# First attention group opened by halves, with exchanged weight columns and one root for two norms

## The chip, the cores and the metric

The kernel runs on 8 cores of one Trainium2 chip: cores 0 to 3 are one die, 4 to 7 the other. The metric is the device time of the slowest core in microseconds; runs are given by their median. Cores 0 to 3 work on the first sequence of the batch, 4 to 7 on the second. Each core does the whole work of its sequence up to the last layer and then only its own quarter of the rows, so no core waits for another.

## The reference, cut to what matters

```python
x = L0_attn_u                                    # 2 x 1024 x 128
x = _layernorm(x + scan_block(x))                # selective scan, both directions, gated, projected
x = _layernorm(x + ffn(x))

def _layernorm(x, eps=1e-05):
    m = mean(x); v = var(x)
    return (x - m) / sqrt(v + eps)

def ffn(x):                                      # 4 layers, H=128, 16 heads, 4 key heads, head 64
    for l in range(4):
        h = x * rsqrt(mean(x * x) + 1e-5) * ln1_w[l]
        q, k, v = h @ wq[l], h @ wk[l], h @ wv[l]
        q = q * cos + rot_half(q) * sin          # rot_half: (-second half, first half) of a head
        k = k * cos + rot_half(k) * sin
        x = clip(x + (softmax(q @ k.T / 8 + causal) @ v) @ wo[l])
        h = x * rsqrt(mean(x * x) + 1e-5) * ln2_w[l]
        x = clip(x + moe(h))                     # 8 experts, top 2
```

The passage of this case is the end of the scan block, the first layer norm, the first RMS norm of layer 0 and the first keys and queries.

## The kernel before

The 1024 rows of a sequence are 8 tiles of 128. The scan block walks 16 units v (8 chunks, two directions) with VectorE, ScalarE, TensorE and GpSimd in turn. Its last four steps go by pairs of tiles from the middle outwards (tiles 3 and 4, then 2 and 5, 1 and 6, 0 and 7): gate, transpose, project, add to the rows (L1346), then `moments` (L1332 to L1334: mean and variance of each tile, every step waiting for the one before), a root on GpSimd (`root`, L813) and `normalise` (L1337).

After that every engine walks one list of slots, `for k in range(NS)`, each issuing in program order what `SLOTS[k]` says for it. A main unit is the attention of one head and one tile of 128 queries: scores on TensorE (L1877, L1878), masked maximum on VectorE (L1469), exponential on ScalarE (L1070), transposes (L1894), product with the values (L1917). `FIRST[0]` is the slot of unit 0. Beside the units stand side jobs, placed by hand in `POSITIONS` and, for layer 0, `POSITIONS_FIRST`, as slots relative to `FIRST[0]`. All side jobs use one PSUM bank, `side_bank`; a job is filled by TensorE in slot k and copied out, mostly by ScalarE, in slot k+1, and the next fill waits for that copy (semaphore `s_sf`). The side jobs that matter here:

- `norm` and `tr`: squares of four tiles, root, scale (L1385 to L1398), transposes (L1800), copy to `hT` and `h_hi` (L1004, L1006), and the rest `h_lo` (L1418). Every number that goes to the fast float format is split in a high and a low part, and a product is three products (`split_product`, L1786 to L1788).
- `qk_split`: the same split of a group's query and key weights, ScalarE (L1115, L1117) and VectorE (L1571, L1573).
- `qk`: keys or two query heads of one key group over 512 columns. TensorE fills the side bank, ScalarE copies it (L1028), SP sends four DMAs (L736) that exchange the halves of each head, VectorE multiplies with cosine (L651) and sine (L655), adds (L1441), ScalarE writes the high part (L1035), VectorE the low part (L1449 for keys, L1456 for queries). The three lags behind a `qk` position are the slots of cosine, high part and low part.
- `v`: values of two tiles (L1817). `x1`: selection of the rows that the core keeps for the end (L1810).

Before, the whole of group 0 (keys, both query pairs, over 512 columns) is finished ahead of unit 0, as are one values job, one selection and the product of a group 1 job.

Of the kernel before, what the change touches and what calls it, by code (L numbers as in the profile page):

```python
# [315 lines left out]
def build(nc, u_tok, u_feat, w_in, conv_w, w_scan_out, rope, rope_own, mask_own, select_own, w_attn, w_o, w_layer,  # L316
          w_gate_up, w_down, out):
    with ExitStack() as ctx:
# [95 lines left out]
        rb = cut(2, CW)  # L414

# [166 lines left out]

        s_swap = [sem("s_swap0"), sem("s_swap1")]
# [85 lines left out]

        def stream(l, w):  # L670

            return x_own if (l, w) == (LAST, 1) else x

        def clips_before(l, w, c):

            return NORM[l, w, c] - NCH
# [91 lines left out]
        def _(pool):  # L768
# [46 lines left out]

            pool.wait_ge(s_rlo, 1)
# [35 lines left out]
            for i in range(2, N_VAR):  # L852
                root(i, tiles_done(i % (NT // 2)))
# [23 lines left out]
        def _(act):  # L877
# [84 lines left out]

            for v in range(NV):
# [1086 lines left out]
```

## Time and profile before

| | us |
|---|---|
| three runs | 1361.35, 1362.31, 1367.13 |
| median | 1362.31 |
| profiled execution | 1367.49 |
| its span, slowest core (6) | 1365.8 |
| spans of cores 0 to 3 | 1358.3, 1354.2, 1356.4, 1356.1 |
| spans of cores 4 to 7 | 1363.9, 1359.6, 1365.8, 1363.1 |
| busy on core 6: TensorE, VectorE, ScalarE, GpSimd | 1244.5, 955.5, 984.2, 123.8 |

The page is of core 6. Its busy shares are means over stages with different limits; the passage from scan to attention is under 30 us of the span and hardly shows in them. In a timeline a row is: start, duration, engine, line, operation, what it writes and reads, count, and in brackets the idle time before it with what ended it.

### The profile page before, as it was taken

The page shows a single profiled execution, that of the slowest core. Times are in us where ns is not written, and L with a number is a line of the kernel's source. Part 1 is how long each engine was busy: PE and PEld are TensorE (multiplying, and loading weights), DVE is VectorE, ACT ScalarE, POOL GpSimd, SP SyncE. Part 2 cuts the span into 40 slices and gives each one's busy share as a digit, 9 for nine tenths or more (in the row PEclk, how much of TensorE's full clock was granted, in tenths as well). Part 3 has the DMA queues.
Part 4 walks back from the last instruction along what each step waited for, and adds up shares of the span by engine and source line. Part 5 has one row for each costly group of instructions (what it writes and reads, how often), then busy time and mean ns, then how long its engine had stood idle before and what let it go on. Part 6 is the DMA issues. An engine that isn't in the chain of part 4 may idle for free.

```text
span 1365.8 us, 25404 instructions; the slowest of 8 cores (1354.2 to 1365.8 us)
## 1 busy us (share of the span) xinstructions
PE 1244.5 (91%) x8163; PEld 988.4 (72%) x8163; DVE 955.5 (70%) x2345; ACT 984.2 (72%) x2453; POOL 123.8 (9%) x136
## 2 busy tenths in 40 slices
PE   8895999999999988989999999899999999988987
PEld 4763777777778866677777788667777778876766
DVE  6676888876644698897675367898876644557844
ACT  4643888878775778888787567888878874657854
POOL 2341000000002220000000032100000001220001
PEclk9785789999999999999999999999999999989997
DMA  4002121101001231110010013221101001121101
GB/s 128 2 1 90 46 56 45 31 20 30 13 18 43 64 99 43 48 46 18 19 29 10 29 55 88 64 56 45 27 20 24 24 13 44 49 75 39 44 12 28
DMA packets 36225, 55.85 MB, mean 41 GB/s; under 512 B 7808, under 2 KB 17024, under 8 KB 35584
## 3 DMA queue, kind: packets, MB, share of 16 engines
q1 hardware_dynamic: 36096, 54.23, 14.7%
q8 instruction: 69, 1.13, 0.3%
q14 instruction: 60, 0.49, 0.1%
HBM read 32.05 MB, written 0.13 MB: 24 GB/s over the span
## 4 chain that ended last, share of the span: by engine, by line
PE 58%; DVE 17%; issue 15%; ACT 7%; DMA 1%; SPq 1%; POOL 1%; ACTq 0%; DVEq 0%; POOLq 0%
PE ps_o L1917 13%; PE ps_t L1894 10%; PE ps_s L1877 7%; PE ps_s L1878 5%; PE ps_t L1952 4%; PE ps_s L1786 3%; ACT arena L1070 3%; PE ps_s L1788 3%; PE ps_s L1787 3%; DVE ps_s L1469 3%; PE ps_o L1844 2%; DVE qs L1456 2%; DVE arena L1189 2%; DVE arena L655 1%; DVE arena L1441 1%
## 5 line engine op out<-in xcount | busy, mean ns | idle before, releaser
L1469 DVE CUSTOM_DVE_ANT_0 ps_s<-ps_s,masks 128x1024 f32<-128x1024 f32 (+7 forms) x416 | 320.6, 783 | 93.0 <-PE ps_s L1878 91.9
L1047 ACT ACTIVATE arena<-ps_t 128x512 f32<-128x512 f32 (+3 forms) x624 | 294.4, 516 | 108.0 <-PE ps_t L1894 107.2
L1070 ACT ACTIVATE arena<-ps_s,negmax 128x1024 f32<-128x1024 f32 (+7 forms) x416 | 321.8, 774 | 39.0 <-DVE negmax L1469 36.2
L1894 PE MATMUL ps_t<-ident,arena 128*128 128x128 f32 x1920 | 284.4, 277 | 8.0 <-ACT arena L1047 3.6
L1877 PE MATMUL ps_s<-k_hi,qs 128*128 128x512 f32 (+2 forms) x624 | 243.8, 394 | 24.8 <-ACT arena L1070 20.4
L1894 PEld LDWEIGHTS ps_t<-ident,arena 128*128 128x128 f32 x1920 | 223.8, 142 | 52.2 <-issue 30.0
L1917 PE MATMUL ps_o<-arena 128*64 128x256 f32 x1920 | 232.1, 387 | 5.5 <-issue 5.2
L1878 PE MATMUL ps_s<-k_lo,qs 128*128 128x512 f32 (+2 forms) x624 | 215.0, 354 | 0.0
L1917 PEld LDWEIGHTS ps_o<-arena 128*64 128x64 f32 x1920 | 132.3, 137 | 77.9 <-issue 23.0
L1877 PEld LDWEIGHTS ps_s<-k_hi,qs 128*128 128x128 f32 x624 | 119.9, 192 | 71.0 <-issue 49.9
L1506 DVE TENSOR_TENSOR arena<-arena,ps_s 128x512 f32<-128x512 f32 (+1 forms) x112 | 72.4, 647 | 97.1 <-ACT arena L1084 92.9
L1878 PEld LDWEIGHTS ps_s<-k_lo,qs 128*128 128x128 f32 x624 | 120.2, 193 | 12.5
L864 POOL TENSOR_TENSOR x<-x,arena 128x512 f32<-128x512 f32 x48 | 62.8, 1308 | 644.6 <-ACT arena L1098 644.6
L1084 ACT ACTIVATE arena<-ps_s 128x512 f32<-128x512 f32 (+1 forms) x112 | 63.3, 570 | 61.8 <-PE ps_s L1788 61.5
L1786 PE MATMUL ps_s<-h_hi,wg_hi 128*128 128x512 f32 (+1 forms) x224 | 92.1, 411 | 16.0 <-DVE wg_lo L1580 9.0
L1952 PEld LDWEIGHTS ps_t<-arena 128*128 128x128 f32 x832 | 101.1, 192 | 5.1 <-DVE arena L1506 1.2
L1952 PE MATMUL ps_t<-arena 128*128 128x128 f32 x832 | 102.6, 276 | 0.2
L1493 DVE TENSOR_TENSOR arena<-ps_o,r_out 128x256 f32<-128x256 f32 x104 | 44.0, 423 | 75.2 <-PE ps_o L1917 58.4
L1098 ACT ACTIVATE arena<-ps_t,comb 128x128 f32<-128x128 f32 x208 | 59.7, 368 | 48.1 <-PE ps_t L1952 48.1
L1070 ACT ACTIVATION_READ_ACCUMULATOR arena<-ps_s,negmax 128x1 f32 x416 | 93.1, 224 | 0.0
L1788 PE MATMUL ps_s<-h_hi,wg_lo 128*128 128x512 f32 (+1 forms) x224 | 86.4, 386 | 0.0
L1787 PE MATMUL ps_s<-h_lo,wg_hi 128*128 128x512 f32 (+1 forms) x224 | 86.3, 385 | 0.0
(216 smaller groups left out, 1770.8 us busy)
## 6 DMA issues: line engine op xcount, KB each, us to landing
arena<-arena SPq DMA_DIRECT2D x328, 64.0 KB, 2.0
arena<-w_gate_up SPq DMA_DIRECT2D x56, 256.0 KB, 2.6
wqkv<-w_attn SPq DMA_DIRECT2D x28, 192.0 KB, 2.4
arena<-w_down SPq DMA_DIRECT2D x4, 1024.0 KB, 5.9
wo<-w_o SPq DMA_DIRECT2D x28, 128.0 KB, 2.1
wlay<-w_layer SPq DMA_DIRECT2D x4, 133.0 KB, 4.6
hT<-u_feat SPq DMA_DIRECT2D x2, 256.0 KB, 4.4
x<-u_tok SPq DMA_DIRECT2D x1, 512.0 KB, 6.4
```

The source lines that it names most:

```text
L1047: act.activation(prob_t[:, quad, p, hh, k0:k1, :], ps_t[:, ch % 2, 0:(k1 - k0) * P].rearrange("p (k n) -> p k n", n=P), ACT.Copy).then_inc ...
L1070: act.activation(prob[:, n % R_PROB, 0:w], scores_of(n, 0, w), ACT.Exp, scale=-1.0, bias=negmax[:, n % R_ROW:n % R_ROW + 1], accum_out=row ...
L1469: dve.tensor_tensor_reduce(out=scores_of(n, 0, w), in0=scores_of(n, 0, w), in1=mask, scale=1.0, scalar=3e38, op0=ALU.add, op1=ALU.min, acc ...
L1506: dve.tensor_tensor(a_t[:, yi % 2, fh, 0:n], sg[:, m % 2, 0:n], bank(m % 2 * 2 + 1)[:, 0:n], ALU.mult)\
L1786: pe.matmul(dst, w_hi, hi, start=True, stop=False)
L1787: pe.matmul(dst, w_hi, lo, start=False, stop=False)
L1788: return pe.matmul(dst, w_lo, hi, start=False, stop=True)
L1877: pe.matmul(dst, q, k_hi[:, g, k0 * P:k0 * P + w], start=True, stop=False)
L1878: ins = pe.matmul(dst, q, k_lo[:, g, k0 * P:k0 * P + w], start=False, stop=True)
L1894: ins = pe.transpose(ps_t[:, ch % 2, k % CT * P:(k % CT + 1) * P], prob[:, n % R_PROB, k * P:(k + 1) * P], ident[:, :])
L1917: ins = pe.matmul(head_rows(j)[hh * HD:(hh + 1) * HD], v_all[:, kt, g * HD:(g + 1) * HD], prob_t[:, j % 2, :, hh, kt, :], start=(kt == 0), ...
L1952: ins = pe.matmul(bank(4 + yi % 2)[:, t * P:(t + 1) * P], a_t[:, yi % 2, fh, t * P:(t + 1) * P], wd[:, e, fh * P:(fh + 1) * P], start=(fh ...
```

## The change

- The weight split of group 0 moves into the scan (units 8 and 10), and two more copies of its weights are made there with the halves of each head exchanged (`exchange`, into `wg_hi` and `wg_lo`, 384 columns).
- `moments` does both tiles' statistics, then both aggregates. For the first four tiles it adds a second variance, `both_var = var * (1 + EPS) + EPS * EPS`, of which one root gives layer norm and the following RMS norm together. GpSimd takes it just before the ordinary root of the pair (`root_both`).
- VectorE writes the four tiles normalised with that root to `hn` first; TensorE transposes them into banks 6 and 7; ScalarE makes `h_hi` by halves of 256 columns and only later `hT`; VectorE normalises tile pairs 0 and 1, makes `h_lo` by halves, then normalises pairs 2 and 3.
- Keys and queries of group 0 for these 512 columns are six pieces of 256 columns: two split products each (plain and exchanged weights) into two banks, VectorE reads both from PSUM with cosine and sine. No side bank, no copy, no DMA. `OPENING` gives the slots of the pieces' products, rotation, high part and low part. Pieces 3 to 5 have their last steps behind unit 0's.
- `POSITIONS_FIRST`: the other side jobs of slots -26 to 14 are placed anew. `x1` 1, `v` 1 and the first job of group 1 now stand behind unit 0; the second weight split moves from -13 to -2, the third from 0 to 6, `norm` and `tr` of the second half from 6 and 10 to 8 and 12.

```diff
+OPENING = [(-5, -6, -6, -3), (-5, -4, -4, -2), (-4, -4, -3, -2), (-3, -3, -1, 0), (-1, 1, 1, 2), (-1, 1, 2, 2)]
+PIECE_BANKS = [(0, 1), (2, 3), (4, 5), (7, 6), (4, 5), (7, 6)]
-    ("qk_split", 0): -57, ("norm", 0, 0): -30, ("x1", 1): -26, ("tr", 0, 0): -20,
-    ("qk", 0, 0, 0): (-13, 2, 5, 6), ("qk_split", 1): -13, ("qk", 0, 2, 0): (-10, 1, 2, 6),
-    ("qk", 0, 1, 0): (-9, 3, 4, 5), ("v", 1): -8, ("qk", 1, 1, 0): (-1, 3, 5, 6), ("qk_split", 2): 0,
-    ("qk", 1, 0, 0): (2, 1, 5, 6), ("v", 0): 3, ("qk", 1, 2, 0): (5, 2, 3, 6), ("x1", 0): 6,
-    ("qk", 2, 0, 0): (7, 1, 7, 9), ("qk", 2, 1, 0): (15, 1, 7, 8), ("qk", 2, 2, 0): (18, 3, 6, 9),
...
+    ('qk_split', 1): -2,
+    ('v', 0): 3,
+    ('v', 1): 5,
+    ('qk', 1, 1, 0): (7, 3, 4, 5),
+    ('qk_split', 2): 6,
+    ('qk', 1, 0, 0): (8, 1, 4, 5),
+    ('norm', 0, 1): 8,
+    ('x1', 0): 9,
+    ('qk', 1, 2, 0): (11, 2, 4, 5),
+    ('tr', 0, 1): 12,
+    ('x1', 1): 14,
+    ('qk', 2, 0, 0): (13, 1, 4, 5),
...
+            def root_both(p):
+                t = CT - 1 - p
+                pool.wait_ge(s_var, NT // 2 + p + 1)
+                pool.tensor_tensor(both_rstd[:, t:t + 1], both_var[:, t:t + 1], neg_half[:, t:t + 1], ALU.pow)\
+                    .then_inc(s_pow1, 1)
...
+                if v == 8:
+                    qk_high(0)
+                if v == 9:
+                    act.wait_ge(s_qhi, 1)
+                    exchange(0, s_swhi)
+                if v == 10:
+                    act.wait_ge(s_qlo, 1)
+                    exchange(1, s_swlo)
...
+                t = CT - 1 - p
+                dve.wait_ge(s_pow1, p + 1)
+                dve.tensor_scalar(hn[:, t, :], x[:, t, :], mean_var[:, t, 0:1], both_rstd[:, t:t + 1],
+                                  ALU.subtract, ALU.mult).then_inc(s_oh1, 1)
...
+            normalise_pair(0)
+            normalise_pair(1)
+            open_low(0)
+            open_low(1)
+            dve.wait_ge(s_ohl, 2)
+            dve.sem_inc(s_hl, 1)
+            normalise_pair(2)
+            normalise_pair(3)
+            def piece_rotate(i):
+                what, cols = PIECES[i][0], piece_cols(i)
+                plain, other = (bank(b)[:, 0:HW] for b in PIECE_BANKS[i])
+                dve.wait_ge(s_op, 2 * i + 1)
+                dve.tensor_tensor(piece_ra[what][:, cols], plain, cos_t[:, cols], ALU.mult).then_inc(s_vs, 1)
+                dve.wait_ge(s_op, 2 * i + 2)
+                dve.tensor_tensor(piece_rb[what][:, cols], other, sin_t[:, cols], ALU.mult).then_inc(s_vs, 1)
+                vs[0] += 2
+                dve.wait_ge(s_vs, vs[0])
+                dve.tensor_tensor(piece_ra[what][:, cols], piece_ra[what][:, cols], piece_rb[what][:, cols], ALU.add)\
+                    .then_inc(s_orot, 1)
...
+            def piece_products(i):
+                if half:
+                    pe.wait_ge(*((s_hh, 1), (s_orot, 3), (s_orot, 4))[what])
+                pe.wait_ge(s_ohl, 2 if what == 0 and half else half + 1)
+                for b, (w_hi, w_lo) in zip(PIECE_BANKS[i], ((wqk_hi, wqk_lo), (wg_hi, wg_lo))):
+                    split_product(bank(b)[:, 0:HW], w_hi[:, 0, col:col + P], w_lo[:, 0, col:col + P],
+                                  h_hi[:, cols], h_lo[:, cols]).then_inc(s_op, 1)
...
+                    if (l, g) == (0, 0) and nk <= CT:
+                        pe.wait_ge(s_olo, PIECES.index((1 + p, qt * P // HW)) + 1)
```

## Rows read from the trace of the kernel before

**Rows 1.** The page: its span line, and the clock by 40 equal slices

```profile
span 1365.8 us, 25404 instructions; the slowest of 8 cores (1354.2 to 1365.8 us)
...
PEclk9785789999999999999999999999999999989997
```

**Rows 2.** Busy time by stretch, core 6: us, PE, PEld, DVE, ACT, POOL, clock, DMA

```profile
112.80:119.70 6.90, 3.18 (x13) 2.54 (x13) 3.18 (x14) 2.04 (x5) 1.01 (x1) 0.50 0.47 177
119.70:136.30 16.60, 8.68 (x17) 4.52 (x17) 9.96 (x16) 6.63 (x12) 0.00 (x0) 0.50 0.25 61
```

**Rows 3.** Chain that ended last, 98 to 137 us: start, duration, what

```profile
123.86 1.97 DMA arena<-arena
```

**Rows 4.** Timeline of VectorE, the last pair of tiles

```profile
109.00 0.42 DVE L1346 TENSOR_TENSOR x<-ps_s,x 128x256 f32<-128x256 f32 x1
...
110.54 0.17 DVE L1334 TENSOR_SCALAR var<-mean_var 128x2 f32<-128x2 f32 x1
```

**Rows 5.** Timeline of GpSimd, the last root of the layer norm

```profile
110.79 0.72 POOL L813 TENSOR_TENSOR rstd<-var,neg_half 128x2 f32<-128x2 f32 x1 [0.92 <-DVE var L1334]
```

**Rows 6.** Timeline of VectorE: pitch of 256 wide operations, query low parts

```profile
98.57 0.42 DVE L1266 TENSOR_TENSOR arena<-arena,ps_t 128x256 f32<-128x256 f32 x1 [0.78 <-PE ps_o L1748]
...
98.90 0.42 DVE L1272 TENSOR_TENSOR hn<-ps_o,arena 128x256 f32<-128x256 f32 x1
...
99.36 0.43 DVE L1284 TENSOR_TENSOR arena<-arena,hn 128x256 f32<-128x256 f32 x1
...
133.38 2.81 DVE L1456 TENSOR_TENSOR qs<-arena,qs 64x512 fp32r<-64x512 f32 x4
```

**Rows 7.** Timeline of TensorE: first product, score pitch, a selection

```profile
119.69 0.77 PE L1786 MATMUL ps_o<-h_hi,wqk_hi 128*128 128x512 f32 x1 [2.17 <-DVE h_lo L1418]
...
136.84 0.41 PE L1877 MATMUL ps_s<-k_hi,qs 128*128 128x256 f32 x1
...
137.06 0.41 PE L1878 MATMUL ps_s<-k_lo,qs 128*128 128x256 f32 x1
...
146.80 1.36 PE L1810 MATMUL ps_o<-x,select 128*128 128x128 f32 x8 [1.23 <-ACT arena L1028]
```

**Rows 8.** Timeline of VectorE, core 6: maxima 0, 4, 20, 36, one cosine

```profile
137.08 0.43 DVE L1469 CUSTOM_DVE_ANT_0 ps_s<-ps_s,masks 128x256 f32<-128x256 f32 x1 [0.89 <-PE ps_s L1878]
...
138.69 0.68 DVE L651 TENSOR_TENSOR arena<-arena,cos_t 128x512 f32<-128x512 f32 x1
...
142.28 0.69 DVE L1469 CUSTOM_DVE_ANT_0 ps_s<-ps_s,masks 128x512 f32<-128x512 f32 x1
...
170.20 0.43 DVE L1469 CUSTOM_DVE_ANT_0 ps_s<-ps_s,masks 128x256 f32<-128x256 f32 x1
...
191.59 0.70 DVE L1469 CUSTOM_DVE_ANT_0 ps_s<-ps_s,masks 128x512 f32<-128x512 f32 x1 [0.29 <-PE ps_s L1878]
```

**Rows 9.** Timeline of VectorE, core 0: maxima 4, 20 and 36

```profile
137.31 0.70 DVE L1469 CUSTOM_DVE_ANT_0 ps_s<-ps_s,masks 128x512 f32<-128x512 f32 x1 [0.60 <-PE ps_s L1878]
...
165.27 0.43 DVE L1469 CUSTOM_DVE_ANT_0 ps_s<-ps_s,masks 128x256 f32<-128x256 f32 x1
...
185.74 0.73 DVE L1469 CUSTOM_DVE_ANT_0 ps_s<-ps_s,masks 128x512 f32<-128x512 f32 x1
```

**Rows 10.** Timeline of all engines in scan units 9 to 11

```profile
78.81 1.14 ACT L969 ACTIVATE arena<-ps_s,arena 128x128 f32<-128x128 f32 x4 [1.26 <-PE ps_s L1724]
...
78.97 1.08 DVE L1284 TENSOR_TENSOR arena<-arena,hn 128x256 f32<-128x256 f32 x1
...
81.31 0.42 DVE L1266 TENSOR_TENSOR arena<-arena,ps_t 128x256 f32<-128x256 f32 x1 [0.64 <-PE ps_o L1748]
```

**Rows 11.** Timeline of ScalarE: a copy of 256 columns from PSUM

```profile
140.13 0.38 ACT L1047 ACTIVATE arena<-ps_t 128x256 f32<-128x256 f32 x1
```

**Rows 12.** Busy time by stretch, slots 4 to 20: core 6, then core 0

```profile
142.20:170.20 28.00, 25.60 (x152) 19.67 (x151) 23.81 (x72) 23.54 (x67) 1.38 (x1) 0.81 0.15 35
...
137.30:165.30 28.00, 23.75 (x152) 18.25 (x151) 23.89 (x72) 23.64 (x67) 1.38 (x1) 0.94 0.13 32
```

More of the change, by code:

```diff
@@ L668, in high_parts, with piece_col, piece_cols, piece_highs @@
                     for h, rows in enumerate((top, bottom)) for pair in range(2)]
+        swapped = [w[:, 0, 0:WQKV].rearrange("p (h a d) -> p h a d", a=2, d=ROT) for w in (wg_hi, wg_lo)]
+        straight = [w[:, 0, :].rearrange("p (h a d) -> p h a d", a=2, d=ROT) for w in (wqk_hi, wqk_lo)]
+        def piece_col(i):
+            what = PIECES[i][0]
+            return QW if what == 0 else (what - 1) * P
+        def piece_cols(i):
+            half = PIECES[i][1]
+            return slice(half * HW, (half + 1) * HW)
+        def piece_highs(i):
+            what, cols = PIECES[i][0], piece_cols(i)
+            if what == 0:
+                return [(k_hi[:, 0, cols], slice(0, P))]
+            return [(qs[rows, 0, 2 * (what - 1) + h, cols], rows) for h, rows in enumerate((slice(0, HD), slice(HD, P)))]
         def stream(l, w):
@@ L674, in clips_before @@
         def clips_before(l, w, c):
[L676 removed]
+            return NORM[l, w, c] - (NCH - 1)
         N_RV = 13
@@ L961, in tile_squares, with qk_high, exchange @@
                 ins.then_inc(s_ssq, 1)
+            def qk_high(i):
+                act.wait_ge(s_wqkv[i % 2], 16 * (i // 2 + 1))
+                done = [ev for ev in ITEMS if qkv_of(ev) == i - 2]
+                if done:
+                    act.wait_ge(s_side, SIDE[done[-1]] + 1)
+                elif i == 2:
+                    act.wait_ge(s_op, 2 * len(PIECES))
+                act.activation(wqk_hi[:, i % 2, 0:QW], wqkv[:, i % 2, 0:QW], ACT.Copy)
+                act.activation(wqk_hi[:, i % 2, QW:], wqkv[:, i % 2, QW:], ACT.Copy, scale=-HD ** -0.5).then_inc(s_qhi, 1)
+            def exchange(part, signal):
+                for a in range(2):
+                    ins = act.activation(swapped[part][:, :, a, :], straight[part][:, :, 1 - a, :].bitcast(F32), ACT.Copy)
+                ins.then_inc(signal, 1)
             for v in range(NV):
@@ L1130, in _, with open_halves, open_copies, piece_high @@
             ins.then_inc(s_mask, 1)
+            def open_halves(half):
+                cols = slice(half * HW, (half + 1) * HW)
+                src = bank(7 - half)[:, 0:HW]
+                act.wait_ge(s_wl[0], 16)
+                act.wait_ge(s_otr[half], 1)
+                act.activation(h_hi[:, cols], src, ACT.Copy, scale=wlay[:, 0, 0:1]).then_inc(s_ohh[half], 1)
+            def open_copies():
+                act.wait_ge(s_ohl, 2)
+                for half in range(2):
+                    cols = slice(half * HW, (half + 1) * HW)
+                    ins = act.activation(hT[:, cols], bank(7 - half)[:, 0:HW], ACT.Copy, scale=wlay[:, 0, 0:1])
+                ins.then_inc(s_hh, 1)
+            def piece_high(i):
+                act.wait_ge(s_orot, i + 1)
+                what, half = PIECES[i]
+                for dst, rows in piece_highs(i):
+                    ins = act.activation(dst, piece_ra[what][rows, piece_cols(i)], ACT.Copy)
+                ins.then_inc(s_ohi, 1)
+            for half in (1, 0):
+                open_halves(half)
+            open_copies()
             for k in range(NS):
@@ L1788, in split_product @@
                 return pe.matmul(dst, w_lo, hi, start=False, stop=True)
+            for half in (1, 0):
+                for t in (2 * half + 1, 2 * half):
+                    pe.wait_ge(s_oh1, CT - t)
+                    ins = pe.transpose(bank(7 - half)[:, t % 2 * P:(t % 2 + 1) * P], hn[:, t, :], ident[:, :])
+                ins.then_inc(s_otr[half], 1)
+            def piece_products(i):
+                what, half = PIECES[i]
+                cols, col = piece_cols(i), piece_col(i)
+                if i == 0:
+                    pe.wait_ge(s_swhi, 1)
+                    pe.wait_ge(s_swlo, 1)
+                if half:
[4 more added lines that the diff above has]
+                                  h_hi[:, cols], h_lo[:, cols]).then_inc(s_op, 1)
             def fill_side(ev):
```

124 lines of the change are left out of this document (98 added, 26 removed).

## The prediction

> **What bounds the kernel now.** I read the page first: one profiled execution of 1367.49 us, its span 1365.8 us on core 6 [rows 1]. The change touches the passage from the scan to the first attention group of layer 0, so I looked there with the busy times by stretch, the chain and the timelines of single engines. Between 112.8 and 136.3 us no engine is full: TensorE is busy 3.2 of 6.9 us and then 8.7 of 16.6 us, VectorE 3.2 and 10.0, ScalarE 2.0 and 6.6, at a granted clock of 0.50 [rows 2]. This passage is bound by latency: root, scale, transpose, split, product, copy, a half swap by DMA (1.97 us in flight [rows 3] after three issues), rotation, split. The first scores run just ahead of VectorE's first maximum, at 137.08 us [rows 8]. Call the maximum of unit n "slot n": slot 4 is at 142.28 and slot 20 at 170.20 us [rows 8]. From slot 4 to 20 the load is different: VectorE 23.8, ScalarE 23.5, TensorE 25.6 of 28.0 us at a clock of 0.81 [rows 12]. Core 0 takes the same 28.0 us for these slots (137.31 to 165.27 [rows 9]) at a clock of 0.94 with TensorE busy only 23.8 [rows 12]. A faster TensorE buys nothing there, so the limit is VectorE with ScalarE, and what the change moves behind slot 4 costs what it costs VectorE. From slot 20 on both kernels have the same order, so the gain at slot 20 is the gain at the end.
>
> **Weights split inside the scan.** The first split of query and key weights (0.7 us of ScalarE, 0.62 of VectorE) and the exchanged copies (4 of ScalarE, 192 columns each, taken as 0.36 us each) move to units 8 to 10 of the scan. In each unit ScalarE gets at most 0.75 us where it sits idle for 1.26 us or more (78.81 [rows 10], the tighter of its two units in turn). VectorE's 0.62 us stand ahead of one decay product, where it next sits idle 0.64 us for TensorE (81.31 [rows 10]). The cover is just enough on core 6: 0, and 0.6 us if it fails.
> A VectorE operation with two SBUF inputs can stretch: the addition of L1284 takes 1.08 us at 78.97 [rows 10] where GpSimd multiplies, against 0.43 at 99.36 [rows 6]. The Trainium skill has the rule for it (SBUF — State Buffer, section "SBUF: two separate sides"): VectorE and GpSimd share one port pair, locked for a whole instruction. By that rule, this trace agreeing, the split would cost 0.66 us more if it met GpSimd, and so would the new normalisations if they used that pair; the sum holds neither.
>
> **From the last variance to the first products.** Before, the last pair's variance is written at 110.71 us [rows 4]. The statistics of a pair now go two by two: two dependent waits fewer and one small operation more, 1.54 us (109.00 to 110.54 [rows 4]) becoming about 1.38; the third pair waits for TensorE anyway, so 0.3 us in all: 110.4. Gone from the path are the second normalisation pass (squares, variance, a second root and scale), the selection products and the 512 wide copies. In their place: root 0.72 [rows 5] to 111.2; one tile normalised, 0.34 to 111.55; one transpose about 0.5 to 112.05; high part of 256 columns on ScalarE, 0.4 (a copy of that width takes 0.38 [rows 11]) to 112.5; low part 0.44 to 112.95; products at 113.1, 6.6 us before the 119.69 of now [rows 7]. GpSimd roots a pair twice now, 1.4 us in pairs that come every 1.45: the last root is not queued. Bounds: 112.6 (no queue, clock still high) and 114.5 (roots queue once, 0.7, and VectorE is behind).
>
> **The opening by halves.** A piece is 6 products of 256 columns at 0.22 us (136.84 to 137.06 [rows 7]), 1.3 us, so four pieces end by 118.6, twice TensorE's old work but not the bound. VectorE normalises the four remaining tiles till 114.4, then does per piece two products 0.34 apart and a dependent sum 0.46 later (98.57, 98.90, 99.36 [rows 6]): 1.14 us. No DMA and no ScalarE copy stands in this. Low parts: key 0.34; queries two of 64 partitions, whose 512 columns take 0.70 each (four in 2.81 [rows 6]), so 0.87. In program order: three rotations with 0.3 of waiting for products, 118.1; key low 0.34 and the fourth rotation, 119.6; two query lows, 121.35; second weight split 0.62, 122.0. TensorE's sixth piece waits for the fourth rotation and runs to 121.05 ahead of the scores, so the first scores stand at 121.1 and slot 0 at 122.0 against 137.08: **15.1 us earlier**. Behind the wait of the fifth and sixth piece all scores queue on TensorE; it ends before VectorE is free, so it costs nothing unless VectorE gets faster.
> Slots 0 to 3 now carry four maxima 1.6, one key low 0.34, two rotations 2.3 and two query lows 1.75: 6.0 us on VectorE, slot 4 at 128.0 against 142.28 [rows 8], **14.3 us earlier**. Bounds: 12 (each of the 10 hand-overs to ScalarE or TensorE costs 0.2 more) and 15.5 (a clock that rises early takes the product waits away).
>
> **What is given back.** Before, VectorE had done by slot 4 what now comes after it: for the group 1 items cosine twice (0.68 at 138.69 [rows 8], 0.61 without what it overlaps with its neighbour), one sine and sum 1.4, the third weight split 0.62: 3.25 us. ScalarE's moved work (four copies, a weight split) is 2.4, TensorE's (four products for values, a selection of 1.36 us as at 146.80 [rows 7], two key or query products) is 4.3 at a clock of 0.81. VectorE's is taken: it has 4.2 us idle of 28.0 now, so the lower bound is 0, and the upper is 7.5: the side bank is now filled in slots 7 to 9 and 11 to 15 in a row, each fill waiting for the copy of the last behind an exponential. Now such a wait costs TensorE 1.23 us once (146.80 [rows 7]), and VectorE nothing. Swaps have 5 us from copy to rotation and need 4.4. I take 3.25 and 1.0 for new waits. SP's queue only gets lighter: the load of the third group's weights stays behind the loads of the experts (its wait is met by then), the next one waits for the second weight split at about 122 with no swap queued behind it before slot 8, and the four swaps per item of group 0 are gone.
> **Sum:** 14.3 - 4.3 = 10.0 us. The profiled execution would be 1367.5 - 10.0 = 1357.5, its span 1355.8. It lies 5.2 us above the median of 1362.31, so the median becomes **1352.3** (0.7%).
>
> **Rivals.**
> (1) The idle time in slots 4 to 20 takes up most of what is moved in, or the start comes at its early bound: gain 12 to 14, time 1349.3. For it: 4.2 us of VectorE idle; against it: most of that idle is waiting in places that stay. Chance 0.13.
> (2) The single side bank becomes the pacemaker of slots 7 to 15: ten side jobs in 16 slots, each behind ScalarE. Eight hand-overs at 0.5 on top of the sum: gain 5 to 7, time 1356.5. For it: the wait at 146.80 is of this kind [rows 7]; against it: units 12 to 15 have one key tile each and are short. Chance 0.17.
> (3) The change does not do what it says: products or rotations of the halves wait for something else (the exchanged weights, bank reuse), so that slot 0 moves by 5 and the give-back stays 4.3: gain 1, time 1361. Nothing in the trace speaks for it. Chance 0.06.
> (4) **Slower:** the lower clock of 0.81, which ends by about 205 us (sixth digit of the clock line, 34 us a slice [rows 1]), lasts longer because TensorE's work is now without its pause. Its price is from slots 20 to 36, where core 6 at 0.81 needs 21.4 us (170.20 to 191.59 [rows 8]) and core 0 at a higher clock 20.5 (165.27 to 185.74 [rows 9]): 0.045 us per us. It decides from 230 us more of it: at 500 us more, 1374. For it: it is there in the scan and again after; against it: it ends in the middle of dense work. Chance 0.04.
>
> **How the numbers follow.** Forecast 0.60 (its own range 1349.5 to 1355), rivals 0.13, 0.17, 0.06, 0.04. The range leaves out rivals 3 and 4 and the edge of 2: 1348 to 1358. A measurement of this kernel tells 0.5% (6.8 us) from no change, so faster means below 1355.5: the forecast 0.58, rival 1 0.13, a third of rival 2, together 0.77. Within 0.5%: 0.18. Slower: 0.05.
>
> **What would show it.** After: first scores near 121 and slot 0 near 122 on core 6; slot 4 near 128; slots 4 to 20 in 32 us in place of 28; slot 20 near 160. No DMA swap before slot 7; VectorE above 80% busy from 114 to 128. Scan end unmoved: the last variance at 110.4 plus or minus 0.6. Wrong if slots 4 to 20 take over 35 us, if TensorE waits for ScalarE's copies of the side bank in most of slots 7 to 15, or if the clock row stays at 0.81 past 210 us.

## The result, and the profile after

The changed kernel takes 1354.03 us (median of six runs, 1351.61 to 1356.2) against 1362.38 of the kernel before (six runs beside it): ratio 0.9935, 95% interval 0.9918 to 0.9953. Its profiled execution took 1355.79 us; its slowest core is now core 5, the others end 4 to 7 us earlier. Ratios here and below leave out the executions in which a whole die ran over 1% longer at a lower clock. The two lines are the page's span and clock:

```profile
span 1354.1 us, 25469 instructions; the slowest of 8 cores (1346.9 to 1354.1 us)
...
PEclk9898899999999999999999999999999999989998
```

The clock line answers to that of [rows 1]: the low digits of the scan's end are gone, because core 6 of before ran its scan at a lower clock (such a core has 0.81 from 70 to 100 us in a repeat, another beside it 0.94). In most profiles some cores do and some don't (in this one none does, in one of the experiments all do), and they reach the last variance up to 7 us apart. So from here on I keep apart the cores whose mean clock is above 0.97 ("clean cores") and those below ("slowed cores"), and count from the start of the last variance (the last write of `var`). Slowed cores decide most times: in 12 of the 16 comparable executions of the changed kernel of which every core is known, and in 40 of 41 of the kernel before, the slowest core is a slowed one.

VectorE of core 0 in the opening, which answers to [rows 4, 5 and 9] (start, duration, what; in brackets what it waited for):

```profile
104.05 0.16 DVE L1476 TENSOR_SCALAR var<-mean_var 128x2 f32<-128x2 f32 x1
104.12 1.27 DVE L1496 TENSOR_SCALAR hn<-x,mean_var,both_rstd 128x128 f32<-128x128 f32 x4
105.31 1.11 DVE L1479 TENSOR_SCALAR x<-x,mean_var,rstd 128x128 f32<-128x128 f32 x4
106.38 0.88 DVE L1508 SCALAR_TENSOR_TENSOR h_lo<-ps_o,wlay,h_hi 128x256 fp32r<-128x256 f32 x2
107.41 1.11 DVE L1479 TENSOR_SCALAR x<-x,mean_var,rstd 128x128 f32<-128x128 f32 x4
108.44 0.42 DVE L1525 TENSOR_TENSOR arena<-ps_s,cos_t 128x256 f32<-128x256 f32 x1
...
113.39 1.74 DVE L1543 TENSOR_TENSOR qs<-arena,qs 64x256 fp32r<-64x256 f32 x4
115.16 0.43 DVE L1428 TENSOR_TENSOR wqk_lo<-wqkv,wqk_hi 128x256 fp32r<-128x256 f32 x1
...
115.70 0.42 DVE L1661 CUSTOM_DVE_ANT_0 ps_s<-ps_s,masks 128x256 f32<-128x256 f32 x1
```

No idle time stands in front of any of these: the passage, which was a chain of waits, is now VectorE's own work from 104 to 115.7 us. Busy time by stretch, answering to [rows 2 and 12] (length, then PE, PEld, DVE, ACT, POOL, clock, DMA); first core 0, then core 5:

```profile
104.00:115.70 11.70, 8.88 (x48) 7.57 (x48) 11.22 (x35) 4.88 (x12) 1.37 (x3) 0.85 0.42 165
122.10:154.20 32.10, 27.17 (x170) 20.60 (x169) 26.94 (x78) 26.41 (x75) 1.01 (x1) 0.96 0.20 48
```
```profile
121.70:157.00 35.30, 30.06 (x166) 23.50 (x165) 26.93 (x77) 26.86 (x75) 1.01 (x1) 0.84 0.18 44
142.00:150.00 8.00, 7.85 (x40) 6.04 (x38) 5.55 (x13) 5.15 (x15) 0.00 (x0) 0.72 0.17 40
```

On core 0 slots 4 to 20 take 32.1 us (28.0 before). On core 5 they take 35.3 with the same VectorE work (26.9 us). Where the difference comes from shows in VectorE's waits on core 5 (what, for whom: us in total, times, longest):

```profile
DVE ps_s L1661 <- PE ps_s L2091: 3.6, 4, 1.9
DVE arena L704 <- DMA arena<-arena: 1.8, 1, 1.8
DVE wqk_lo L1428 <- ACT wqk_hi L1050: 1.8, 2, 1.1
```

The second line is the sine rotation of the second group 1 item, at 136.91 us. It waits for its half swap. What stands behind it on VectorE and ScalarE comes later too, and TensorE pauses 2.54 us for ScalarE's high part of the second norm, against 1.43 us on core 4, which has no late swap:

```profile
140.61 0.79 PE L1973 MATMUL ps_o<-h_hi,wqk_hi 128*128 128x512 f32 x1 [2.54 <-ACT h_hi L1108]
```
```profile
139.56 0.50 PE L1973 MATMUL ps_o<-h_hi,wqk_hi 128*128 128x512 f32 x1 [1.43 <-ACT h_hi L1108]
```

Then the granted clock falls (0.72 of the 2.4 GHz level from 142 to 150, a mixture of both levels; 1.00 there on core 4), and VectorE waits 1.94 us for the scores of its maximum at 147.84 us. Cores 2 and 5 of this profile have both, the late swap and the fall. The half swaps on core 5, and the DMA queues in the us in which the late one flew:

```profile
DMA to landing us min/median/max: 1.9/2.0/3.8
```
```profile
q1 hardware_dynamic: 59, 0.07, 28.6%
q8 instruction: 1, 0.02, 9.1%
```

The queue named "instruction" moved one packet of 0.02 MB in that us; 9.1% of 16 engines is 1.46 us of one of them. Where this packet fell among the swaps (cores 2, 5 and 7 here, core 6 of a repeat) one landed at 3.0 to 3.9 us; where it came after them (cores 3, 4 and 6 here, core 5 of the repeat) all landed by 2.0. The Trainium skill describes such a packet (Runtime: NRT & Kernel Launch, section "Instruction fetch mechanics": each engine fills its instruction store in blocks of 16 KiB by a DMA queue of its own, the cost "mostly hidden"). The size agrees; the cost here was not hidden, 1.8 us behind one half swap.

### The profile page after: what moved, and what is told of

Its sections match the earlier page's. It is cut to its first block, busy times and chain, and to the rows that moved or that the text cites. A ratio compares the mean times of both kernels' runs of the same rounds, so it can differ in the third digit from the quotient of the medians.

```text
span 1354.1 us, 25469 instructions; the slowest of 8 cores (1346.9 to 1354.1 us)
## 1 busy us (share of the span) xinstructions
PE 1236.7 (91%) x8190; PEld 984.3 (73%) x8190; DVE 952.4 (70%) x2358; ACT 984.4 (73%) x2461; POOL 125.5 (9%) x139
## 4 chain that ended last, share of the span: by engine, by line
PE 58%; DVE 16%; issue 15%; ACT 8%; DMA 1%; SPq 1%; POOL 1%; ACTq 0%; DVEq 0%; POOLq 0%
PE ps_o L2134 12%; PE ps_t L2109 10%; PE ps_s L2090 7%; PE ps_s L2091 5%; PE ps_t L2169 5%; PE ps_s L1973 3%; PE ps_s L1974 3%; PE ps_s L1975 3%; ACT arena L1175 3%; DVE ps_s L1661 2%; PE ps_o L2053 2%; DVE arena L1312 2%; DVE arena L704 1%; DVE qs L1648 1%; DVE arena L1633 1%
## 5 line engine op out<-in xcount | busy, mean ns | idle before, releaser
L2090 PE MATMUL ps_s<-k_hi,qs 128*128 128x512 f32 (+2 forms) x624 | 243.6, 394 | 20.4 <-ACT arena L1175 18.4
L2109 PEld LDWEIGHTS ps_t<-ident,arena 128*128 128x128 f32 x1920 | 223.0, 141 | 52.2 <-issue 31.7
L2091 PEld LDWEIGHTS ps_s<-k_lo,qs 128*128 128x128 f32 x624 | 119.5, 191 | 12.8
L1973 PE MATMUL ps_s<-h_hi,wg_hi 128*128 128x512 f32 (+1 forms) x226 | 94.3, 417 | 15.6 <-DVE wg_lo L1763 8.6
L1203 ACT ACTIVATE arena<-ps_t,comb 128x128 f32<-128x128 f32 x208 | 59.6, 367 | 48.6 <-PE ps_t L2169 48.6
```

The lines of the kernel that those rows point to most:

```text
L1973: pe.matmul(dst, w_hi, hi, start=True, stop=False)
L2090: pe.matmul(dst, q, k_hi[:, g, k0 * P:k0 * P + w], start=True, stop=False)
L2091: ins = pe.matmul(dst, q, k_lo[:, g, k0 * P:k0 * P + w], start=False, stop=True)
L2109: ins = pe.transpose(ps_t[:, ch % 2, k % CT * P:(k % CT + 1) * P], prob[:, n % R_PROB, k * P:(k + 1) * P], ident[:, :])
```

## The experiments

Slots in us from the start of the last variance, from the timelines of clean cores where nothing else is said (one number where they agree to 0.1):

| kernel | slot 0 | slot 4 | slot 20 | slots 4 to 20 |
|---|---|---|---|---|
| before (6 cores, two profiles) | 26.5 to 27.5 | 31.7 to 33.3 | 58.8 to 61.2 | 27.0 to 28.0 |
| changed (14 cores, three profiles) | 11.6 to 11.9 | 17.6 to 18.1 | 49.6 to 53.6 | 32.0 to 35.8 |
| before, slowed (10 cores, two profiles) | 26.5 | 31.6 to 31.7 | 59.5 to 59.7 | 27.9 |
| changed, slowed (10 cores, two profiles) | 11.7 to 11.9 | 17.7 to 18.3 | 51.5 to 51.6 | 33.2 to 33.9 |
| two roots | 16.0 to 16.1 | 21.9 to 22.5 | 53.9 | 31.4 to 32.0 |
| whole columns | 15.6 | 22.7 | 55.8 | 33.1 |
| both of these undone | 19.8 | 26.9 | 58.2 to 58.4 | 31.3 to 31.5 |
| pairs first | 12.8 | 18.8 | 52.2 | 33.4 |
| pieces first (6 cores) | 16.1 to 16.3 | 20.4 to 20.8 | 51.7 to 54.8 | 31.2 to 34.0 |
| before, side jobs moved | 27.1 to 27.3 | 30.8 to 31.2 | 62.0 to 62.4 | 31.2 |
| before, side jobs moved, slowed (6 cores) | 27.2 to 27.9 | 31.6 to 32.2 | 65.1 to 65.4 | 33.0 to 33.5 |
| selections later, slowed (8 cores) | 11.7 to 11.9 | 17.7 to 18.3 | 49.8 to 50.9 | 31.5 to 33.3 |
| norm later (6 cores) | 11.7 to 11.9 | 17.6 to 18.3 | 48.9 to 51.4 | 31.1 to 33.2 |
| low parts later | 11.1 to 11.3 | 17.3 to 17.4 | 46.9 to 49.9 | 29.5 to 32.6 |

**The changed kernel again, twice.** Nothing edited.

> The changed kernel once more, nothing edited: it says what repeats. On the undisturbed cores of its first profile slot 0 (the maximum of unit 0) stood at 115.6 to 116.9 us, slot 4 at 122, slot 20 at 154.2, slot 36 at 174.7 and the last unit at 1301 us. My theory: the gain at slot 20 (11.1 us against the kernel before on core 0) is the gain at the end, and the 2 to 4 us that are missing at the end are TensorE's clock, which dips at other places in each execution. Then the dips to 0.83 to 0.95 that two or three cores showed at 470 to 490 and 830 to 850 us sit elsewhere or on other cores, and the span of the slowest core lies anywhere from 1350 to 1355. Rival: the loss is tied to the new order and repeats at the same places on most cores, with a span of 1354.

> The changed kernel, nothing edited, beside the others on this chip. It repeats +11.7 (slot 0), +17.7 to 18.0 (slot 4) from the start of the last variance, and slots 4 to 20 in 32.0 to 32.7 us on undisturbed cores, 1191 to 1196 us from slot 20 to the end; the ratio to the kernel before is 0.993 to 0.995. Rival: the earlier figures were one chip's; slots 4 to 20 differ by over 1 us.

On clean cores slots 0 and 4 stand where they stood in the first profile, and the ratio of the second repeat is 0.9938 (0.9916 to 0.996); for the first there is none. The span of the first repeat was 1357.5 us, outside the 1350 to 1355 that I had, as six of its cores were slowed ones. On clean cores slots 4 to 20 spread to 35.8, which my expectation had not: in the second repeat cores 6 and 4, with swaps landing at 3.9 and 3.4 us, take 35.8 and 34.1, cores 5 and 7, with none over 2.0, take 32.2 and 32.1. From slot 20 to the end it is 1191.8 to 1194.4 us.

The slowed cores of the repeats are what the prediction was about, since it was worked out on such a core. Core 4 of the first repeat:

```profile
110.68 0.16 DVE L1476 TENSOR_SCALAR var<-mean_var 128x2 f32<-128x2 f32 x1
...
122.57 0.42 DVE L1661 CUSTOM_DVE_ANT_0 ps_s<-ps_s,masks 128x256 f32<-128x256 f32 x1
...
128.66 0.70 DVE L1661 CUSTOM_DVE_ANT_0 ps_s<-ps_s,masks 128x512 f32<-128x512 f32 x1
...
162.25 0.42 DVE L1661 CUSTOM_DVE_ANT_0 ps_s<-ps_s,masks 128x256 f32<-128x256 f32 x1
```
```profile
128.66:162.25 33.59, 30.38 (x170) 23.11 (x169) 27.02 (x78) 26.72 (x75) 1.01 (x1) 0.80 0.19 46
```

At this clock TensorE is the fullest engine (30.4 of 33.6 us; 25.6 of 28.0 before [rows 12]), and slots 4 to 20 take 5.6 us more than before, where clean cores give back about 4. So a slowed core gains 8.1 us at slot 20 (59.6 to 51.6), a clean one without a late swap about 10. From slot 20 to the end slowed cores take 1191.5 to 1195.6 us before (mean 1193.8) and 1192.9 to 1196.2 now (mean 1194.2): there nothing is lost.

**One root undone.** The chain of two norms is put in front of the opening (the edit is shortened here):

```diff
-    if i >= NT // 2: root_both(i - NT // 2)
+ root_own()                      # behind all roots, for tiles 0 to 3
+ for p in range(NT // 2): normalise_pair(p)
+ ... squares of tiles 0 to 3; both_var = ssq / DM + EPS
+ dve.wait_ge(s_pow1, 1);  hn[:, t, :] = x[:, t, :] * both_rstd[:, t]
```

> The changed kernel with the chain of two norms put back in front of the opening: all eight tiles normalised, squares of tiles 0 to 3, a second variance, a second root, then the scale, tile by tile; exchanged weights, halves and the later order stay. From the last variance to the end of the last scaled tile the kernel before needed 4.34 us to the start of the scale (110.71 to 115.59 less 0.54 for the weight split between), and four tiles take 1.1, against 1.2 now: products 4.2 us later than 106.65. Four normalisations of 0.28 no longer stand between the low parts and the first rotation, so slot 0 comes 3.2 to 3.6 us later. By my theory slot 20 and the end shift by the same 3.4 (time 1357.5). Rival: idle time in slots 4 to 20 takes up part of a later start, and slot 20 shifts by 1.5 or less (time 1355).

Slot 0 comes 4.3 us later (16.0 against 11.7), I had 3.2 to 3.6: the first rotation now idles 0.84 us for its products, which I had left out. The root's round trip alone is the 1.12 us of idle time here:

```profile
107.25 0.17 DVE L1510 TENSOR_SCALAR both_var<-ssq 128x4 f32<-128x4 f32 x1
108.54 0.90 DVE L1514 TENSOR_TENSOR hn<-x,both_rstd 128x128 f32<-128x128 f32 x4 [1.12 <-POOL both_rstd L889]
...
112.33 0.43 DVE L1525 TENSOR_TENSOR arena<-ps_s,cos_t 128x256 f32<-128x256 f32 x1 [0.84 <-PE ps_s L1975]
```

The start shifts what follows: slot 20 is 3.7 to 4.2 us behind the changed kernel's cores without a late swap, so idle time does not take a later start up. The ratio to before is 0.9968 (0.9939 to 0.9996): faster than before still, on the slow side of the changed kernel's, with overlapping intervals.

**Halves undone.**

```diff
-HW = CW // 2
-PIECES = [(what, half) for half in range(2) for what in range(3)]
+HW = CW
+PIECES = [(what, 0) for what in range(3)]
-PIECE_BANKS = [(0, 1), (2, 3), (4, 5), (7, 6), (4, 5), (7, 6)]
+PIECE_BANKS = [(0, 1), (2, 3), (4, 5)]
+OPENING = [(-5, -6, -6, -3), (-5, -4, -4, -2), (-4, -1, 0, 1)]
```

> The changed kernel without the halves: each of key and two queries is one piece of 512 columns (three pieces in bank pairs 0-1, 2-3, 4-5), all four transposes in one bank, one high and one low part; exchanged weights and one root stay. Product groups take 6 x 0.43 us at the half clock instead of 6 x 0.21. The first query's products end at 112.4, its rotation, high part (0.55) and two low parts of 0.70 end at 115.8: slot 0 at 116.8 to 117.3, 1.3 us later than in the changed kernel, but only one query's low part (1.4 us) stands behind it, so slot 4 shifts by no more than 1 us either way, slot 20 and the end too (time 1354 plus or minus 1). Rival: the halves are what brings the start forward, and slot 4 comes 3 us or more later (time 1357).

I was wrong here: slot 0 is 3.9 us later, not 1.3, and slot 4 4.6 to 5.1 us. About 1.6 us of the 3.9 is the third rotation, which I had placed ahead of slot 0 (scores ready at 118.0, maximum at 119.60). But also VectorE now waits for TensorE inside each rotation, and the low part of the query waits 0.73 us for ScalarE:

```profile
109.20 0.69 DVE L1523 TENSOR_TENSOR arena<-ps_s,cos_t 128x512 f32<-128x512 f32 x1 [0.61 <-PE ps_s L1972]
110.41 0.69 DVE L1525 TENSOR_TENSOR arena<-ps_s,sin_t 128x512 f32<-128x512 f32 x1 [0.52 <-PE ps_s L1972]
...
112.97 0.69 DVE L1525 TENSOR_TENSOR arena<-ps_s,sin_t 128x512 f32<-128x512 f32 x1 [0.54 <-PE ps_s L1972]
...
115.72 1.39 DVE L1541 TENSOR_TENSOR qs<-arena,qs 64x512 fp32r<-64x512 f32 x2 [0.73 <-ACT qs L1246]
```

TensorE, in turn, stands 4.08 us before the scores of unit 2, behind the second query's low part. With 256 columns TensorE, ScalarE and VectorE hand over twice as often and overlap, so the rival of this expectation was right. Ratio to before 0.9958 (0.9926 to 0.9989).

**Both undone.** Only exchanged weights and later side jobs are left.

> The changed kernel with pieces of 512 columns and with the chain of two norms: only the exchanged weight columns (no half swap by DMA, no copy out of the banks) and the later side jobs are left of the change. So far, from the start of the last variance: before 26.6, changed 11.7, two roots 16.0, whole columns 15.6. By my theory the parts add, as they stand one behind the other on the path: slot 0 at +19.9, so that the exchange with what else was moved is worth 6.7 us and the two others 4.3 and 3.9. Rival: the two share waits, slot 0 at +18 or less.

19.8 for 19.9: these two parts add. Of 14.9 us at slot 0 one root is worth 4.3 and the halves 3.9. The 6.8 us that are left belong to the exchange (no half swap, no copy out of the banks) together with all else that was moved away (selection, values, weight split). No run undoes the exchange alone; the side jobs moved alone, further down, bring slot 0 no earlier.

**The last four normalisations put back in front.**

```diff
-normalise_pair(0); normalise_pair(1)
-open_low(0); open_low(1)
-normalise_pair(2); normalise_pair(3)
+for p in range(NT // 2): normalise_pair(p)
+open_low(0); open_low(1)
```

> The changed kernel with one thing undone: VectorE normalises all eight tiles of x before the low parts of the halves, instead of four of them behind (1.12 us at 107.04). My theory: the low parts wait for nothing else, so the first products move from 106.65 to about 107.7; the first rotation, which now waits behind the four tiles and not for its products, moves by less: slot 0 0.5 to 1.0 us later, and the end by the same. Rival: the place is without effect, slot 0 within 0.2 us.

Slot 0 comes 1.1 us later, at +12.8: all four operations count, since the first rotation, which had stood behind them, now idles for its products:

```profile
106.00 2.13 DVE L1479 TENSOR_SCALAR x<-x,mean_var,rstd 128x128 f32<-128x128 f32 x8
108.05 0.87 DVE L1508 SCALAR_TENSOR_TENSOR h_lo<-ps_o,wlay,h_hi 128x256 fp32r<-128x256 f32 x2
109.76 0.42 DVE L1523 TENSOR_TENSOR arena<-ps_s,cos_t 128x256 f32<-128x256 f32 x1 [0.84 <-PE ps_s L1973]
```

Slots 4 to 20 take 33.4 us here with no swap late. On both clean cores TensorE's clock falls in them; on core 6:

```profile
142.22 0.50 PE L1971 MATMUL ps_o<-h_hi,wqk_hi 128*128 128x512 f32 x1 [1.42 <-ACT h_hi L1108]
```
```profile
142.00:147.00 5.00, 4.58 (x21) 4.17 (x21) 4.44 (x12) 2.87 (x11) 0.00 (x0) 0.66 0.29 66
```

The pause ahead of it is 1.42 us, as on the changed kernel's cores that keep their clock. The clean cores of the whole columns show the same (33.1 us, a clock of 0.78 to 0.80 from 142 to 150 us on core 4).

**All pieces ahead of slot 0.** `OPENING` with its last three rows (-3, -3, -1, -1), (-3, -2, -1, -1), (-3, -2, -1, -1).

> The changed kernel with all six pieces rotated and split ahead of the maximum of unit 0. Two rotations (2.3 us), the second key low part (0.34) and two query low parts (1.75) move ahead of slot 0: slot 0 at +16.1 from the last variance in place of +11.7. By my theory the start at slot 4 is the sum of VectorE's work, whichever side of slot 0 it stands on: slot 4 at +17.8 to 18.4 against +17.7 to 18.0. Rival: the work behind slot 0 fills waits that VectorE has there anyway, and slot 4 comes 1.5 us or more later, at +19.5 or over.

Slot 0 as expected, slot 4 not: +20.4 to 20.8, the rival's side. The same VectorE work costs 2.8 us more ahead of slot 0, since behind it it filled waits. Without it VectorE waits 2.78 us for the scores of unit 4:

```profile
125.09 0.70 DVE L1661 CUSTOM_DVE_ANT_0 ps_s<-ps_s,masks 128x512 f32<-128x512 f32 x1 [2.78 <-PE ps_s L2091]
```

Two of its clean cores wait 1.4 to 1.5 us for a swap. TensorE pauses 2.20 us behind it on core 4 and 2.16 on core 5. Core 4 keeps its clock and takes 32.4 us for slots 4 to 20; core 5 loses it (0.50 from 144 to 146 us) and takes 34.0.

**The give-back alone.** The kernel before with the positions of its side jobs as in the changed kernel (shortened):

```diff
-("x1", 1): -26, ("qk_split", 1): -13, ("v", 1): -8, ("qk", 1, 1, 0): (-1, 3, 5, 6), ("qk_split", 2): 0,
-("qk", 1, 0, 0): (2, 1, 5, 6), ("qk", 1, 2, 0): (5, 2, 3, 6), ("x1", 0): 6, ("qk", 2, 0, 0): (7, 1, 7, 9),
+("qk_split", 1): -2, ("v", 1): 5, ("qk_split", 2): 6, ("qk", 1, 1, 0): (7, 3, 4, 5), ("qk", 1, 0, 0): (8, 1, 4, 5),
+("norm", 0, 1): 8, ("x1", 0): 9, ("qk", 1, 2, 0): (11, 2, 4, 5), ("tr", 0, 1): 12, ("qk", 2, 0, 0): (13, 1, 4, 5), ("x1", 1): 14,
```

> The kernel before with nothing but the positions of its side jobs changed to those of the changed kernel (value, copy and group 1 items behind slot 3; second norm at 8). It prices the give-back alone. My sum says slots 4 to 20 take 32.1 us instead of 28.0, slot 0 moves by less than 1 us earlier, so slot 20 and the end come 3.3 to 4.1 us later than in the kernel before: time 1366. Rival (nothing is given back, the 32.1 us are the halves' own, or the idle time takes it): 28 to 29.5 us for slots 4 to 20, time 1362 to 1363.

Slots 4 to 20 take 31.2 in place of 27.0 to 28.0, at least 3.2 more, and slot 20 is at +62.2 in place of +59.9 in the mean. On slowed cores it is 33.0 to 33.5 in place of 27.9, 5.1 to 5.6 more, so nearly the whole give-back comes from the jobs there too. The expectation's 3.3 to 4.1 us at slot 20 missed both: 2.3 on clean cores, 5.4 to 5.8 on slowed ones. The changed kernel's further 0.8 us on clean cores come with its own opening. TensorE's clock in this stretch is 1.00 here and 0.96 on the changed kernel's core 0:

```profile
136.20:167.40 31.20, 26.10 (x170) 19.73 (x168) 26.95 (x77) 25.73 (x73) 1.01 (x1) 1.00 0.20 49
```

**What limits slots 4 to 20.** Two kernels take work away: `("x1", 0): 21, ("x1", 1): 22` for 9 and 14, and `("norm", 0, 1): 28, ("tr", 0, 1): 32` for 8 and 12.

> The changed kernel with its two selections of own rows (side jobs at slots 9 and 14, 1.36 us of TensorE and a copy by ScalarE each, nothing on VectorE) moved to slots 21 and 22. It tells what limits slots 4 to 20 (32.0 us in the changed kernel). By my theory VectorE does (27.0 of 32.7 us busy, its waits for TensorE 1.8 us in two places): the slots shrink by 0.5 us or less, and slots 20 to 36 stay at 20.5. By the rival (the single side bank is the pacemaker) two of ten fills go, with 1 to 1.4 us each: slots 4 to 20 take 29.5 to 30, and slots 20 to 36 grow by up to 1. At the end: same within 0.5 us, or 1 to 2 us faster.

> The changed kernel with the second norm (squares 0.86, variance 0.1, scale 0.6, low part 0.6: 2.2 us of VectorE; a transpose and two copies) moved from slots 8 and 12 to slots 28 and 32. By my theory (VectorE limits) slots 4 to 20 shrink from 32.0 to 29.8 or a little less, and slots 20 to 36, where VectorE is busy 18.6 of 20.5 us, grow from 20.5 to 21.5 to 22.7: together 0 to 1.2 us faster at slot 36 and at the end. Rival: slots 4 to 20 are limited by the hand-overs between engines; then both stretches change by less than 1 us.

Without the selections all eight cores were slowed ones, so they compare with the slowed cores of the changed kernel: 31.5 to 32.2 us for slots 4 to 20 on seven of them against 33.2 to 33.9, 1.6 us less in the mean (the eighth waits 1.25 us for a swap and takes 33.3). I had 0.5 or less, the side bank's rival 2 to 2.5. TensorE's busy time falls from 30.4 to 28.3 us. So at this clock the work of TensorE counts; whether as work or as fills of the side bank, this run can't tell, since it takes away both.

Without the norm's 2.2 us of VectorE the clean cores take 31.1 to 33.2 us, the two with no late swap 31.1 and 31.3 against 32.0 to 32.2: about 0.9 less, where I had 2.2. Its core 0:

```profile
122.00:153.30 31.30, 27.12 (x166) 20.21 (x165) 25.14 (x68) 25.49 (x73) 0.00 (x0) 0.96 0.21 49
153.30:177.80 24.50, 20.30 (x130) 15.95 (x131) 20.79 (x73) 18.87 (x62) 1.01 (x1) 0.93 0.22 54
```

VectorE's busy time falls from 26.9 to 25.1, the stretch by 0.8. Both kernels pay in slots 20 to 36: 23.4 to 24.9 us without the selections (20.8 to 21.4 on the changed kernel's slowed cores), 23.7 to 24.4 without the norm (20.5 on its clean cores). Both are still faster than before (0.9953 with 0.9936 to 0.9971, and 0.9958 with 0.9943 to 0.9973).

**The kernel before again.**

> The kernel before once more, nothing edited, for its stages on undisturbed cores. Cores 0 to 3 of its first profile: slot 0 130.6 to 131.7, slot 4 136.1 to 137.6, slot 20 163.2 to 165.5, from slot 20 to the product of expert half 96 in layer 3 1161.9 to 1164.0 us. My theory: that last stretch repeats at 1161 to 1164, and the changed kernel's 1163 to 1168 is longer by the stages in which TensorE restarts between layers. Rival: it spreads to 1168 here too, and the difference is chance.

From slot 20 to the end of the span before takes 1190.4 to 1193.3 us (six cores, mean 1191.9), the changed kernel 1191.8 to 1197.1 (ten cores of its first two profiles, mean 1194.3). The difference of means, 2.4 us, is spread. Between the first additions of expert results on GpSimd in neighbouring layers the means differ by 0.6, 0.9 and 1.1 us; from slot 20 to the first of them by 0.1, behind the last by -0.3. In each stretch but the last the ranges of the two kernels meet or overlap. On slowed cores the difference is 0.4. The expectation had the stages in which TensorE restarts between layers as the cause; the runs don't single them out. Part is chance; whether all of it is stays open.

**Low parts later.** A version made from the waits seen:

```diff
+late = {1: 5, 3: 20, 4: 21}     # split number: slot behind whose maximum VectorE makes the low part
-if SLOTS[k]["qk_split"]:
+if SLOTS[k]["qk_split"] and SLOTS[k]["qk_split"] not in late:
     qk_low(SLOTS[k]["qk_split"])
+for i, at in late.items():
+    if k == FIRST[0] + at: qk_low(i)
```

> The changed kernel with the low parts of three weight splits moved on VectorE alone (ScalarE's parts stay): the second split's from ahead of slot 0 (0.55 us at 115.01) to behind the maximum of unit 5, into the wait of 1.34 us ahead of the maximum of unit 6; the fourth's from slot 19, where VectorE waits 1.09 us for its high part, to slot 20, and the fifth's to 21. Counted from the start of the last variance (after: slot 0 at +11.7, slot 36 at +70.1 to 70.8 us). My theory: VectorE's waits at named places are what can be won. Slot 0 at +11.1, slot 6 at least 0.5 earlier, slot 36 at +68.9 to 69.6: 1.0 to 1.5 us earlier, and the end too. Rival (all three engines are at 27 of 32 us in slots 4 to 20, so a wait that is filled comes back elsewhere): slot 0 0.55 earlier, slot 36 within 0.3 us of the changed kernel.

Slot 0 comes 0.35 to 0.55 earlier. The split fills the wait ahead of unit 6's maximum, 1.34 us on core 4 of the changed kernel, 0.32 here:

```profile
125.54 0.42 DVE L1428 TENSOR_TENSOR wqk_lo<-wqkv,wqk_hi 128x256 fp32r<-128x256 f32 x1
125.88 0.28 DVE L1430 SCALAR_TENSOR_TENSOR wqk_lo<-wqkv,wqk_hi 128x128 fp32r<-128x128 f32 x1
126.48 0.70 DVE L1661 CUSTOM_DVE_ANT_0 ps_s<-ps_s,masks 128x512 f32<-128x512 f32 x1 [0.32 <-PE ps_s L2095]
```

Behind slot 20 a part of the gain is lost again (1.86 us of waiting for ScalarE at 155.80). On the same four cores of the same chip (4 to 7), slot 36 stands at 71.7, 69.7, 72.0 and 69.0 against 72.4, 70.7, 74.0 and 70.6 of the changed kernel, 1.3 us earlier in the mean, and the ends 2.2 to 3.3 us earlier. On the slowed cores 0 to 3 slot 36 comes only 0.5 us earlier (72.4 against 72.9), and those set the time. The ratio to before is 0.9934 (0.9907 to 0.9961) against 0.9938: the times don't tell the two apart.

## Why the prediction was right, and where it was not

**The time.** 1352.3 was forecast, 1354.03 measured, inside the range; the gain 8.35 us where 10.0 was forecast. The sign and the order of size came out, with misses on the way. The profiled execution (1355.8 against 1357.5) is near by luck: the forecast was added up on a slowed core, this profile has none, and its slowest core is one with a late swap.

**From the last variance to slot 0: right.** 11.6 us predicted (110.4 to 122.0), 11.6 to 11.9 measured; slot 4 17.6, measured 17.6 to 18.3. From this mark the gain at slot 4 is 14.5 us in the mean of clean cores and 13.7 on slowed ones, for 14.3. In this profile the mark itself is at 103.7 to 105.2, not 110.4, since none of its cores ran the scan at the lower clock; five of the six slowed cores of the first repeat have it at 110.2 to 110.7, the sixth at 109.6. The scan carried the weights' splits at no cost that shows: on clean cores the last variance starts at 103.6 to 105.7 (mean 104.4) against 103.7 to 105.1 (mean 104.5), so the 0.3 us that the shorter statistics should have given don't show either. The split at 76.18 us took 0.41 and 0.28 us. It met no work of GpSimd, whose product had ended at 75.98; the addition ahead of it, beside that product, took 1.21. The four normalisations take 1.11 us at 105.31, with GpSimd's root beside the first of them (till 105.54), and 1.11 at 107.41 without. So the sum was right to hold nothing for the port pair that the Trainium skill names (SBUF — State Buffer, section "SBUF: two separate sides"), and the trace shows the sharing only on the addition.

**"A faster TensorE buys nothing there, so the limit is VectorE with ScalarE": the step that failed for the slowed cores.** The give-back was priced by VectorE's moved work, 3.25 us, and 1.0 for waits. On clean cores that fits: 32.0 to 32.2 us for slots 4 to 20 where nothing waits for a swap, for 32.2 predicted, and the jobs alone cost 3.2 to 4.2 (27.0 to 28.0 became 31.2). But on slowed cores the moved work pushes TensorE from 25.6 to 30.4 us busy, 4.8 more (4.3 was named for it in the prediction and not taken), and the stretch from 27.9 to 33.6: 5.6 us given back in place of 4.3. There a higher clock does buy something now, about 1.5 us. These cores set nearly all times, and their gain of 8.1 us at slot 20 is near the 8.35 of the time. On clean cores the cause was not right either: taking 2.2 us off VectorE gave about 0.9. All three engines have 26 to 27 of 32 us there and wait for each other in turn. Rival 2, the side bank, falls by TensorE's waits for copies out of that bank in slots 4 to 20: four on core 0, 2.3 us in all, of which 1.4 for the second norm's high part, and three on the slowed core shown above, 1.4 us in all. The rival asked for one in most of slots 7 to 15.

**"Swaps have 5 us and need 4.4": wrong too.** The second item's copy, on ScalarE, and its rotation, on core 4 (timelines), and the same rotation on core 5:

```profile
129.84 0.60 ACT L1133 ACTIVATE arena<-ps_o 128x512 f32<-128x512 f32 x1
```
```profile
135.12 0.69 DVE L704 TENSOR_TENSOR arena<-arena,sin_t 128x512 f32<-128x512 f32 x1
```
```profile
136.91 0.69 DVE L704 TENSOR_TENSOR arena<-arena,sin_t 128x512 f32<-128x512 f32 x1 [1.83 <-DMA arena<-arena]
```

On core 4 the copy ends at 130.44 and VectorE would be free at 135.00; the rotation begins at 135.12. So the swaps have 4.6 us and need 4.7, with no margin, and one swap held up beside the fetch of instructions is enough. Of the 24 cores of the three profiles 15 have a swap that landed at 2.9 to 3.9 us, the others none over 2.1; on 13 VectorE waits for a swap, 0.2 to 2.0 us. On clean cores up to 0.9 us of it cost 0.7 or less; the four with about 1.5 or more lost TensorE's clock too, and took 34.1 to 35.8 us for slots 4 to 20. In the profiled execution this made core 5 the slowest by 4 us. It does not explain the other two slow ones of the six: three stand at 1351.6 to 1352.6 us, three at 1355.5 to 1356.2, and in the two of these that were not profiled the late cores (1354.5; 1353.8 and 1353.1) have mean clocks of 0.962 to 0.965, those of slowed cores.

**"The gain at slot 20 is the gain at the end": right on slowed cores, not quite on clean ones.** The order is the same, and slots 20 to 36 take 20.5 us in both on clean cores. Core 0 has gained 11.1 us at slots 20 and 36 (165.27 to 154.18, 185.74 to 174.65), but 8.7 at the end (1358.3 to 1349.6). The missing 2.4 us lie in places where both kernels vary, as told above.

The rivals: (1) did not happen; (2) and (3) fall as told, though on slowed cores the gain of 8.1 us lies between the forecast and rival 2; (4) falls on the slowed cores, the only ones that can show it: the clock of 0.81 ends by about 175 us on those of the first repeat and by about 196 on those of the second, as on slowed cores of before in its two profiles, and slots 20 to 36 take 20.8 to 21.4 us there, 20.5 to 21.4 before. The short fall that made core 5 slow is another: each of the four waits of about 1.5 us or more came with one, but the clean cores of two other kernels have it without a late swap, and one core with a late swap does not have it. What decides is open.

## What to carry to other kernels

Price a latency chain from a mark just ahead of it, link by link: undoing two of its parts one by one and together agreed to 0.1 us. Ask on which cores the time is set, and price moved work for each engine at the clock that those cores have: what VectorE limits at one clock TensorE can limit at the other. Compare experiments core by core at like clocks. In a stretch in which three engines are each at five sixths, don't count with the busiest: look for the single waits, and move ready work into them. A transfer that is just in time has no margin: late landings here came 0.9 to 1.9 us late.

## What was not expected of the hardware

- One packet of the instruction queue (0.02 MB, about 1.46 us of a DMA engine) among the half swaps, and one swap of 2.0 us landed at 3.0 to 3.9 us (4 of 4 cores; 0 of 4 where the packet came after them). Which core it hits changes from run to run.
- A rotation 1.8 us late (136.91) was followed by a pause of TensorE of 2.54 us and a granted clock of 0.72 from 142 to 150 us, and the stretch became 3.3 us longer, nearly twice the wait. A fall of this kind also came without a late swap (0.66 from 142 to 147 us, with the four normalisations in front), so the late swap is not its only way.
- Slots 4 to 20 took 28.0 us before at a clock of 0.81 and at 0.94 alike; with the moved work in them they take 33.6 at 0.80 and 32.1 at 0.96.
- Splitting 512 columns into two times 256 cost TensorE nothing: its pitch was 0.21 us against 0.43 at the half clock, and the hand-overs overlapped.
